# Causal mask of the transposed scores: mask matmuls replaced by a GpSimd select on the exponentials and 16 coarse mask rows

**Profiler page.** The page is one execution under the profiler, slowest core; times in us unless marked ns, Lnnn a source line. Parts: engine busy times, 40 slices in busy tenths (PEclk is TensorE's granted clock), DMA queues, the critical chain, the costliest instruction groups (busy, mean ns, idle before and its releaser), DMA issues.

```text
span 719.7 us, 13049 instructions
## 1 busy us (share of the span) xinstructions
PE 698.2 (97%) x5036; PEld 601.7 (84%) x5036; DVE 470.0 (65%) x977; ACT 420.1 (58%) x634; POOL 195.2 (27%) x170
## 2 busy tenths in 40 slices
PE   7879999999999999999999999999999999999997
PEld 4767888988888888888888888888888988888886
DVE  7898844478676787767877667877575643343333
ACT  3444433334877877877876877777877843233322
POOL 6464200110424424324333333432424210000000
PEclk9999999999999999999999999999999999999999
DMA  3742001413303303205104015025000000000000
GB/s 112 232 128 76 9 1 25 52 14 44 47 1 46 45 1 60 33 1 74 17 10 76 7 23 67 3 37 83 2 2 3 1 31 1 1 0 30 1 1 29
DMA packets 24910, 25.65 MB, mean 36 GB/s; under 512 B 2578, under 2 KB 23058, under 8 KB 24850
## 3 DMA queue, kind: packets, MB, share of 16 engines
q1 hardware_dynamic: 24850, 24.83, 18.2%
HBM read 9.80 MB, written 2.10 MB: 17 GB/s over the span
## 4 chain that ended last, share of the span: by engine, by line
PE 71%; DVE 12%; ACT 8%; issue 5%; POOL 1%; DMA 1%; SPq 0%; DVEq 0%; ACTq 0%
PE ps L813 39%; PE ps L864 7%; PE ps L866 6%; PE ps L867 6%; ACT Pf L476 2%; DVE T L628 2%; DVE dT L610 2%; PE ps L985 2%; ACT L433 2%; PE ps L962 2%; PE ps L1008 2%; PE ps L926 2%; PE ps L967 1%; PE ps L907 1%; DVE wf L620 1%
## 5 line engine op out<-in xcount | busy, mean ns | idle before, releaser
L813 PE MATMUL ps<-yT,WU 128*128 128x512 f32 x768 | 201.6, 398 | 4.8 <-POOL WU L361 4.8
L813 PE MATMUL ps<-yT,WG 128*128 128x512 f32 x762 | 201.8, 400 | 0.1
L813 PEld LDWEIGHTS ps<-yT,WU 128*128 128x128 f32 x768 | 142.1, 189 | 34.7 <-POOL WU L361 5.9
L383 POOL TENSOR_TENSOR Pl<-Pf,Ph 128x768 f16<-128x768 f32 x64 | 105.9, 1658 | 191.5 <-ACT Ph L483 191.4
L813 PEld LDWEIGHTS ps<-yT,WG 128*128 128x128 f32 x762 | 134.2, 188 | 23.5 <-issue 0.2
L628 DVE TENSOR_TENSOR T<-ps,T 128x512 f32<-128x512 f32 x120 | 82.6, 688 | 107.1 <-PE ps L813 89.5
L437 ACT ACTIVATE ih<-T 128x512 fp32r<-128x512 f32 x120 | 75.8, 632 | 119.8 <-DVE T L628 119.5
L864 PE MATMUL ps<-WD,ih 128*128 128x256 f32 x480 | 139.9, 291 | 3.1 <-POOL WD L361 2.1
L867 PE MATMUL ps<-WD,il 128*128 128x256 f32 x480 | 135.0, 281 | 0.0
L866 PE MATMUL ps<-WD,ih 128*128 128x256 f32 x480 | 134.7, 281 | 0.0
L433 ACT ACTIVATE T<-ps 128x512 f32<-128x512 f32 x120 | 71.7, 598 | 100.8 <-PE ps L813 100.3
(11 more groups left out here) (115 smaller groups left out, 888.4 us busy)
## 6 DMA issues: line engine op xcount, KB each, us to landing
QS<-HL SPq DMA_DIRECT2D x48, 128.0 KB, 4.5
KS<-HL SPq DMA_DIRECT2D x48, 128.0 KB, 4.4
out<-X SPq DMA_DIRECT2D x8, 256.0 KB, 2.4
X<-in_x SPq DMA_DIRECT2D x1, 1536.0 KB, 7.1
wqs<-in_wqkv SPq DMA_DIRECT2D x1, 768.0 KB, 4.9
X<-in_x SPq DMA_DIRECT2D x2, 256.0 KB, 3.0
pk<-in_gate_pk SPq DMA_DIRECT2D x4, 128.0 KB, 2.8
sc<-in_gate_sc SPq DMA_DIRECT2D x4, 128.0 KB, 2.4
```

The costliest lines, as they stand in the source:

```text
L383: pool.tensor_tensor(Pl[:, p % 2], Pf[:, p % 2], Ph[:, p % 2], ALU.subtract).then_inc(pl_done, 1)
L813: mm = pe.matmul(out, w[:, a, kt, col], b(kt), start=(kt == 0 and j == 0), stop=(kt == KT - 1 and j == 2))
```

**Old kernel.**

| | us |
|---|---|
| measured, median of 3 runs | 720.8 (720.62 to 722.71) |
| the profiled execution's own time | 721.77 |
| its span in the profile | 719.7 |
| TensorE matmuls busy | 698.2 (97%) |
| VectorE busy | 470.0 (65%) |
| ScalarE busy | 420.1 (58%) |
| GpSimd busy | 195.2 (27%) |
| stretch 178 to 577 us: TensorE busy | 395.35 of 399 |

**Computes.**

```python
scores = jnp.einsum('bqhd,bkhd->bhqk', q, k) * scale
scores = scores + bias[None, :, None, :]
causal = jnp.tril(jnp.ones((S, S), dtype=bool))
scores = jnp.where(causal[None, None, :, :], scores, -1e9)
p = jax.nn.softmax(scores, axis=-1)
ctx = jnp.einsum('bhqk,bkhd->bqhd', p, v).reshape(B, S, D)
...
x = x + 0.5 * ffn(layernorm(x))
x = x + attention(layernorm(x))
x = x + 0.5 * ffn(layernorm(x))
```

**Change tried.** The mask matmuls of the transposed scores are left out. GpSimd sets the exponentials above the diagonal to zero, in place in Pf, and ScalarE makes its copy after that. So that the exponential of a masked score stays in bounds, 16 more rows in the stacks of queries and keys add a large negative number wherever the key's group of 16 lies after the query's. These rows are built once by GpSimd and copied in by four DMAs. ScalarE's order changes: the copy of a step's second pair moves behind the first GELU of the next step, and in the first step of a sequence the copy of the first pair moves behind the rows of the keys' projection.

```diff
--- before.py
+++ after.py
@@ -32,6 +32,7 @@
 PAIRS = H // 2
 HALF = PAIRS // 2
 CH = 512
+STAIR = 16
 WARM = 12
 EPS = 1e-5
 EXP_SHIFT = 15 * float(np.log(2.0))
@@ -113,6 +114,7 @@
         CT = sb("CT", [P, 2, KT, S], F32R)
         MT = sb("MT", [24, S], BF16)
         warm = sb("warm", [1, 1], F32)
+        stair = sb("stair", [STAIR, 2, S], BF16)
 
         region = (cursor[0] + 31) // 32 * 32
         QS, e = place("QS", [P, 2, PAIRS, 2, S], BF16, region)
@@ -135,6 +137,9 @@
         wa_in = sem("wa_in")
         const_done = sem("const_done")
         const_init = sem("const_init")
+        stair_set = sem("stair_set")
+        stair_done = sem("stair_done")
+        stair_st = sem("stair_st")
         vx_ones = sem("vx_ones")
         dec1 = sem("dec1")
         dec2 = sem("dec2")
@@ -189,6 +194,7 @@
         m_rows = sem("m_rows")
         st_ready = sem("st_ready")
         exp_done = sem("exp_done")
+        p_masked = sem("p_masked")
         ph_done = sem("ph_done")
         pl_done = sem("pl_done")
         pv_done = sem("pv_done")
@@ -296,6 +302,11 @@
             for b in range(2):
                 sp.dma_start(KS[6 * HD:6 * HD + 6, b], auxr[0:6 * H]).then_inc(aux_st, 16)
                 sp.dma_start(QS[6 * HD:6 * HD + 3, b], auxr[3 * H:6 * H]).then_inc(aux_st, 16)
+            sp.wait_ge(stair_done, 2)
+            for b in range(2):
+                for w, t in enumerate((KS, QS)):
+                    sp.dma_start(t[6 * HD + 6:6 * HD + 6 + STAIR, b].rearrange("r p a s -> r (p a) s"),
+                                 stair[:, w].unsqueeze(1).to_broadcast([STAIR, 2 * PAIRS, S])).then_inc(stair_st, 16)
 
             def stack_rows(j, t):
                 for part, done, n in ((0, qk_hi, 2), (1, qk_mid, 1), (2, qk_lo, 1)):
@@ -343,6 +354,19 @@
                                pattern=[[-1, P]], channel_multiplier=1).then_inc(const_done, 1)
             pool.memset(Vx[:, :, :, :, 3 * HD], 1.0).then_inc(vx_ones, 1)
 
+            def staircase():
+
+                pool.memset(stair[:, 0], 1.0).then_inc(stair_set, 1)
+                pool.memset(stair[:, 1], 0.0).then_inc(stair_set, 1)
+                pool.wait_ge(stair_set, 2)
+                pool.affine_select(out=stair[:, 1], in_=stair[:, 1], compare_op=ALU.is_ge, fill=-30208.0, base=0,
+                                   pattern=[[1, S]], channel_multiplier=-S // STAIR).then_inc(stair_done, 1)
+                pool.affine_select(out=stair[:, 0], in_=stair[:, 0], compare_op=ALU.is_ge, fill=0.0, base=0,
+                                   pattern=[[1, S]], channel_multiplier=-S // STAIR).then_inc(stair_set, 1)
+                pool.wait_ge(stair_set, 3)
+                pool.affine_select(out=stair[:, 0], in_=stair[:, 0], compare_op=ALU.is_ge, fill=0.0, base=S // STAIR - 1,
+                                   pattern=[[-1, S]], channel_multiplier=S // STAIR).then_inc(stair_done, 1)
+
             def inv_std(k):
                 pool.wait_ge(bn2, SUB * (k + 1))
                 pool.tensor_tensor(ve[:, :], mv[:, :, 1], epst[:, :], ALU.add).then_inc(ve_done, 1)
@@ -374,6 +398,14 @@
                 xt = X[:, 2 * j:2 * j + 2, :]
                 pool.wait_ge(yn_a, 2 * (j + 1))
                 pool.tensor_tensor(xt, xt, bo_sb[:].unsqueeze(1).to_broadcast([P, 2, D]), ALU.add).then_inc(xb_done, 1)
+
+            def p_mask(c, p):
+
+                k = 8 * c + p
+                part = Pf[:, p % 2, :, 0:2 * P].rearrange("p a (b q) -> p a b q", b=2)
+                pool.wait_ge(exp_done, k + 1)
+                pool.affine_select(out=part, in_=part, compare_op=ALU.is_ge, fill=0.0, base=0,
+                                   pattern=[[0, 2], [0, 2], [1, P]], channel_multiplier=-1).then_inc(p_masked, 1)
 
             def p_low(c, p):
                 k = 8 * c + p
@@ -393,6 +425,8 @@
                     for n in (n0, n0 + 1):
                         for r in rounds_at(f, n):
                             w_low(r)
+                    if u == 3 and c == STEPS[0]:
+                        staircase()
                     if u == 0 and batch(c + 2):
                         inv_std_att(c + 2)
                     if u == 0 and batch(c - 1):
@@ -405,7 +439,9 @@
                     if u == 1 and odd and f + 1 < 2 * TILES:
                         inv_std(f + 1)
                     if batch(c):
+                        p_mask(c, 2 * u)
                         p_low(c, 2 * u)
+                        p_mask(c, 2 * u + 1)
                         p_low(c, 2 * u + 1)
 
         @block.scalar
@@ -479,7 +515,7 @@
                 k = 8 * c + p
                 if k >= 2:
                     act.wait_ge(pv_done, k - 1)
-                act.wait_ge(exp_done, k + 1)
+                act.wait_ge(p_masked, k + 1)
                 act.activation(Ph[:, p % 2], Pf[:, p % 2], ACT.Copy).then_inc(ph_done, 1)
 
             def context_high(c):
@@ -502,6 +538,10 @@
                     N = NT * f + n0
                     last = odd and u == 3 and f + 1 < 2 * TILES
                     gelu(N)
+                    if u == 0 and batch(c - 1):
+                        p_high(c - 1, 7)
+                    if u > 0 and batch(c):
+                        p_high(c, 2 * u - 1)
                     if N == 0:
                         w_high(3)
                     for r in rounds_at(f, n0 - 1):
@@ -528,9 +568,10 @@
                     inter_high(N + 1)
                     if batch(c):
                         exps(c, 2 * u)
-                        p_high(c, 2 * u)
                     if u == 0 and batch(c + 1):
                         qk_high(c + 1, 1)
+                    if batch(c):
+                        p_high(c, 2 * u)
                     if u == 1 and batch(c):
                         max_copy(c, 1)
                     if u == 3 and batch(c + 1):
@@ -539,7 +580,6 @@
                         y_high(f + 1, 1, UP)
                     if batch(c):
                         exps(c, 2 * u + 1)
-                        p_high(c, 2 * u + 1)
                     if u == 0 and batch(c + 1):
                         qk_middle(c + 1, 1)
                     if f == 0 and odd and u == 2:
@@ -956,16 +996,15 @@
                 pe.wait_ge(mx_done, maxed)
                 if k > 0:
                     pe.wait_ge(exp_done, k)
+                else:
+                    pe.wait_ge(stair_st, 64)
                 b = c % 2
                 for a in range(2):
-                    r = slice(0, 6 * HD + 6)
+                    r = slice(0, 6 * HD + 6 + STAIR)
                     pe.matmul(ps[:, SCORE + a, 128:384], KS[r, b, p, a, 0:P], QS[r, b, p, a, 0:2 * P], start=True, stop=False,
                               skip_group_check=True)
-                    pe.matmul(ps[:, SCORE + a, 0:128], KS[r, b, p, a, P:2 * P], QS[r, b, p, a, P:2 * P], start=False, stop=False,
-                              skip_group_check=True)
-                for a in range(2):
-                    mm = pe.matmul(ps[:, SCORE + a, 0:256], mask[:, :], identb[:].unsqueeze(1).to_broadcast([P, 2, P]),
-                                   start=False, stop=True, skip_group_check=True)
+                    mm = pe.matmul(ps[:, SCORE + a, 0:128], KS[r, b, p, a, P:2 * P], QS[r, b, p, a, P:2 * P], start=False,
+                                   stop=True, skip_group_check=True)
                 mm.then_inc(st_ready, 1)
 
             def values(c, p):
```

**Outcome.** Change in run time: +4.3%.

The kernel with the change takes 753.2 us (750.57 to 754.96, 4 runs) against 720.8 before. The ratio is 1.0428, with a 95% interval of 1.0396 to 1.046: slower by some 32 us, beyond the predicted range.

The account below looks back on a forecast made before the run. The prediction took TensorE to bound the kernel in the attention stage. Its terms summed as 720.8 + 16 - 3.5 + 2.4 = 736 us, set to 734 because some delay may be absorbed, range 718 to 746.

Parts of the forecast that it names:

- the three terms below: Attention steps: 16 us lost in second and fourth, 3.5 us gained in third, 2.4 us lost in first.
- The wait for the select between the two exponentials: Second and fourth steps: select 0.9 us plus handover 0.1 us delays second exponential and next scores; 16 us lost.
- tight steps: Second and fourth of four steps: ScalarE full between exponentials, next scores waiting; 1.0 us lost each, mask matmuls return nothing.
- The third step hides the select: Third step: output projection between the two scores hides the select; 8 times 0.44 us, 3.5 us gained.
- The first step: First step: copy follows the rows of keys, 0.85 us later; 0.3 us net loss on each of 8, 2.4 us.
- The mask matmuls: Attention's transposed scores: two matmuls of 256 columns dropped per pair, 0.22 us per pair, 13.9 us at most.
- The faster outcome: Whole kernel: short select, ScalarE's slack takes it everywhere, nearly all 13.9 us kept; about 708 us, chance of faster 0.17.

**Why the prediction was wrong.**

**The main cause was missed: the select stood in GpSimd's queue behind a wait.** The prediction let the select start as soon as its exponential ended. The attention of a sequence goes in four steps of two pairs of heads, and in the second step of every odd sequence GpSimd's program has the next tile's inverse deviation ahead of the select, and that waits for VectorE's statistics. In one such step of the changed kernel the exponential ended at 362.69, GpSimd was idle for 5.49 us until the statistics came, and the select started at 365.91. ScalarE's copy waited 3.95 us, and TensorE 4.03 us for the second exponential. Then the granted TensorE clock was 0.57 on average over 8 us. Four such steps grew by 20.6 us in all, of 27.85 us for all steps. With the selects moved ahead of that wait, and nothing else, the four steps grew by 2.0 us, and the kernel took 732.85 us beside 723.47 of the kernel before on the same chip: 1.41% slower, where it had been 4.28% slower at 753.2 us. On 720.8 us that ratio makes 731 us, within the predicted range of 718 to 746 us; the three terms below, 14.9 us in the forecast, then came to 9.6 us. The Trainium skill, "PSUM — Partial Sum Buffer", section "Engine vs sequencer instructions", calls the queues of ScalarE, VectorE and GpSimd strict FIFO; by that rule, the select could not pass the waiting operation, and the trace agrees with its 5.49 us.

The trace before the change already had the wait: GpSimd idle for 5.46 us until VectorE's statistics, and the remainder of a pair started 2.29 us after its copy was done (348.87 to 351.16). It cost nothing there, as no one needed the remainder soon. The change put an operation behind it that ScalarE needs at once.

**The wait for the select between the two exponentials: right in kind, too large in size.** The term was 1.0 us for each second and fourth step of a sequence, 16 us for 16 steps in which ScalarE is full between the two exponentials. The select took 0.643 us, not 0.9. With the selects moved ahead of the statistics' wait, the second exponential of a second step came 0.79 us later than before (2.77 us after the first instead of 1.98), and these tight steps grew by 0.4 to 0.7 us as a rule. All second and fourth steps then grew by 2.65 + 2.01 + 4.55 = 9.2 us. With a select of the same length kept on GpSimd, on another tile, and the copy no longer waiting for it, that growth went (to -0.42 - 0.52 + 0.27 = -0.67 us), and the kernel took 720.1 us against 723.5 of before on the same chip. So it is the wait, not GpSimd's load.

**The third step hides the select: right.** 3.5 us gained was the forecast; the eight steps became 3.33 us shorter in all, 3.08 with the selects moved ahead of the statistics' wait.

**The first step: right in kind, too small in size.** 2.4 us of loss was forecast for the copy placed behind the keys' rows; 3.44 us was seen. In the kernel whose copy does not wait, putting that copy back ahead of the rows brought the second exponential of a typical first step 0.74 us closer to the first, made the first steps 3.2 us shorter in the trace and the kernel 2.0 us faster (720.1 to 718.1 us, on two chips, with intervals that overlap). The copy itself had stood further back than the 0.85 us of the forecast: behind the rows it started 3.39 us after the start of its exponential, and ahead of them 0.98 us.

**The mask matmuls gave little back.** The most they could give was put at 13.9 us; 0.22 us for each of 64 pairs makes 14.1. The prediction said that the tight steps return nothing of it; this holds to about 0.1 us a step: with no wait for the select and the copy in its old place, the steps were 4.58 us shorter in all than before, 3.57 of it in the third steps. The time there, 718.1 us, is 0.66% under before. The faster outcome that the prediction allowed for, 708 us with all waits hidden, was thus not reached even with these waits taken out. My expectation of 706 to 714 us for the kernel without the wait, which took 720.1 us, made the same error: it took the third step's 0.43 us for every step. In all these kernels GpSimd still did a select for each pair; what the matmuls give back without one was not measured.

**Something else in the first stage.** The profiled execution after the change was 5.1 us late at its first exponential. GpSimd's two subtractions of weights at 41.73 us took 6.08 us, where before they took 1.59. With the selects moved ahead, a change far behind that point, they took 1.59 us and the first exponential came at 177.81 us, earlier than the 178.78 of before; in the two kernels whose copy does not wait they took 1.60 and 1.59 us. So I take this for chance between executions, not for an effect of the change; two of the four timed runs were at 750.6 and 751.6 us and two at 754.9 and 755.0. Why these subtractions stalled was not tried.

**What to carry to other kernels.**

Before work is put on an engine that looks idle, read what stands ahead of it in that engine's program and what that waits for: here an engine that had been 27% busy started the select 3.2 us late. A wait that costs nothing today becomes a cost when work that another engine needs at once is placed behind it, and in three of four such places TensorE stood for 4.0 us and had a slower clock behind that. And work taken off the busiest engine pays in the steps where that engine ends last: of 13.9 us of matmuls, about 4.6 us came back with the new waits taken away, most of it in the third steps.

**What the runs showed of the hardware.**

The lower clock behind a standstill of TensorE came on top of the delay itself. In the changed kernel's step at 361.81 us, a second step of an odd sequence, the second exponential came 5.84 us after the first instead of 1.98, 3.86 us late, and the step was 6.08 us longer: 2.2 us more. The granted clock was 1.00 up to 367 us, into the standstill, and 0.57 on average in the 8 us from there. In the two other steps with such a standstill (4.00 and 4.02 us) the exponential was late by 3.85 and 3.86 us, the clock was 0.79 over 8 us and 0.62 over 9 us around its end and behind it, and the steps grew by 1.4 and 2.5 us more than the delay. In the fourth such step, in the last sequence, TensorE's longest wait was 1.32 us, the clock stayed at 1.00, and a delay of 3.52 us made the step only 2.88 us longer. The Trainium skill, "TensorE: Matmul & The Clock Gate", Part 1, says that the array falls to 1.2 GHz when idle and returns to 2.4 GHz by activity; the trace agrees, with 2.91 us for six matmuls that took 1.63 us at full clock.

In the changed kernel, where the second copy of a step stands behind the next GELU, GpSimd's remainder (Pl, what the half-precision copy leaves) meets a VectorE subtraction of two SBUF tiles (il). The timeline after the change, VectorE and GpSimd:

```profile
355.93 1.66 POOL L415 TENSOR_TENSOR Pl<-Pf,Ph 128x768 f16<-128x768 f32 x1 [1.68 <-ACT Ph L519]
...
356.96 1.17 DVE L672 TENSOR_TENSOR il<-T,ih 128x512 fp32r<-128x512 f32 x1 [0.70 <-ACT ih L473]
...
357.55 1.61 POOL L390 TENSOR_TENSOR v<-v,Vx 128x512 f32<-128x512 f32 x1
```

The subtraction, 0.69 us as a rule, took 1.17 us and ended 0.54 us after GpSimd's remainder did; the next GpSimd operation, 1.16 us before the change, took 1.61 us. Over the run the mean of the VectorE subtraction went from 692 to 799 ns, 12.8 us more busy time. In the timeline from 170 to 620 us of the changed kernel, every such subtraction that took over 0.8 us ran beside such a remainder or, once, beside a GpSimd addition of the bias (L400), and none that took 0.7 us or less did. The Trainium skill, "SBUF — State Buffer", section "Who interferes with whom", says that a VectorE instruction with two SBUF inputs contends with a GpSimd instruction that reads SBUF, and calls the port pair that the two engines share an exclusive lock; these rows agree. It was no large part of the loss: the kernel whose copy does not wait for the select had the same slow subtractions (mean 806 ns) and was 0.38% faster than before.
